# TensorE's recurrence unrolled and padded, with the second inner state's key scores and softmax moved

## The edit

On TensorE the loop of 4 rounds is written out, 10 small bfloat16 matmuls whose result nobody reads stand ahead of it, and one stands in each chunk. a1 moves from behind the a0 of the next chunk to the end of its own chunk, behind the second spread `xs`. `sums(0)` moves from the end of a chunk to the next one, behind a0, cut in two halves. VectorE takes the maximum and subtraction of the second state's softmax (xmax, xsub) first in a chunk, and ScalarE its exponential (e2) right behind the two copies. SyncE's load of the next key block waits for a0 in place of a1. The loops of the other engines stay.

```diff
@@ -872,6 +872,12 @@
             mm.then_inc(st_pe.mark("rates"), 1)
             phase_a_done(pe)
 
+            def keep_busy(count):
+
+                for _ in range(count):
+                    pe.matmul(bank[4][:, 0:2 * KT * KEYS], identb[:], mask_sb[:, 0:2].rearrange("p a b -> p (a b)"), start=True, stop=True)
+
+            keep_busy(10)
             pe.wait_ge(st_dve.sem, st_dve.at(0, "in"))
             pe.transpose(bank[3][:, 3 * P:4 * P], w_in_now, ident[:]).then_inc(st_pe.mark("turn"), 1)
             pe.wait_ge(st_dve.sem, st_dve.at(0, "out"))
@@ -894,9 +900,10 @@
                         mm = pe.matmul(dst[j * NST:(j + 1) * NST, x], by_tile(pb)[:, j, x], rows[:, j * PP + x], start=True, stop=True)
                 return mm
 
-            def sums(j):
-
-                return pe.matmul(bank[RUN_BANKS[j]][:], causal, kv[:, j], start=True, stop=False, skip_group_check=True)
+            def sums(j, part=None):
+
+                cols = slice(0, 512) if part is None else slice(part * 256, (part + 1) * 256)
+                return pe.matmul(bank[RUN_BANKS[j]][:, cols], causal, kv[:, j, cols], start=part != 1, stop=False, skip_group_check=True)
 
             def add_state(js, w_out, parts=range(INNER)):
 
@@ -917,33 +924,36 @@
             grid = lambda t, n: t.rearrange("p (x n) -> p x n", n=n)
             pe.wait_ge(st_dve.sem, st_dve.at(0, "x1"))
             pe.wait_ge(st_pool.sem, st_pool.at(0, "no_kv"))
+            pe.wait_ge(st_pool.sem, st_pool.at(0, "no_k"))
+            scores(grid(bank[2][:, 3 * P:4 * P], CHUNK), st_in1, kq_blk[1][:, :, :, 0, BLOCK - CHUNK:BLOCK], range(JJ)).then_inc(st_pe.mark("no_x"), 1)
             sums(1)
-            sums(0)
-            with pe.Fori(0, ROUNDS) as n:
+            for n in range(ROUNDS):
                 dve, pool, act, mine = re_dve, re_pool, re_act, re_pe
                 for i in range(CPR):
                     c = n * CPR + i
                     buf, now = i // CPB, slice(i % CPB * CHUNK, (i % CPB + 1) * CHUNK)
-                    past, then = (i - 1) % CPR // CPB, slice((i - 1) % CPB * CHUNK, ((i - 1) % CPB + 1) * CHUNK)
                     if i % CPB == 0:
                         pe.wait_ge(blk_loaded[buf], 16 * 3 * JJ * (n + 1))
                     every, before_last = range(JJ), w_out_2[(i - 1) % 2]
                     pe.wait_ge(dve.sem, dve.before(c, "xi"))
                     pe.wait_ge(act.sem, act.before(c, "xi"))
                     scores(grid(bank[0][:, 0:2 * P], 2 * CHUNK), st_in2, kq_blk[buf][:, :, :, :, now], every).then_inc(mine.mark("a0"), 1)
-                    scores(grid(bank[2][:, 3 * P:4 * P], CHUNK), st_in1, kq_blk[past][:, :, :, 0, then], every).then_inc(mine.mark("a1"), 1)
+                    pe.wait_ge(act.sem, act.before(c, "rv3"))
+                    pe.wait_ge(pool.sem, pool.before(c, "kv0"))
+                    sums(0, 0)
                     for t, name in enumerate(("rawk", "rawq")):
                         pe.wait_ge(act.sem, act.at(c, name))
                         mm = pe.transpose(bank[1][:, t * P:(t + 1) * P], a_copy[:, t], ident[:])
                     mm.then_inc(mine.mark("traw"), 1)
+                    pe.wait_ge(act.sem, act.at(c, "e2"))
+                    pe.transpose(bank[2][:, 2 * P:3 * P], e_2, ident[:]).then_inc(mine.mark("te2"), 1)
+                    sums(0, 1)
                     pe.wait_ge(act.sem, act.at(c, "e1"))
                     pe.transpose(bank[0][:, 3 * P:4 * P], e_1, ident[:]).then_inc(mine.mark("te1"), 1)
 
                     pe.wait_ge(act.sem, act.before(c, "rv2"))
                     pe.wait_ge(pool.sem, pool.before(c, "kv2"))
                     sums(2)
-                    pe.wait_ge(act.sem, act.at(c, "e2"))
-                    pe.transpose(bank[2][:, 2 * P:3 * P], e_2, ident[:]).then_inc(mine.mark("te2"), 1)
                     add_state((0, 1), before_last).then_inc(mine.mark("r01"), 1)
 
                     pe.wait_ge(rows_loaded[i % 2], 16 * 2 * JJ * (n * (CPR // 2) + i // 2 + 1))
@@ -979,6 +989,7 @@
                     add_state((2, 3), before_last, (0, 1))
                     pe.wait_ge(act.sem, act.at(c, "eb1"))
                     pe.transpose(bank[1][:, 3 * P:4 * P], e_b[:, 1], ident[:]).then_inc(mine.mark("tb1"), 1)
+                    keep_busy(1)
                     pe.wait_ge(dve.sem, dve.at(c, "xb0"))
                     pe.wait_ge(act.sem, act.at(c, "xb0"))
                     updates(grid(bank[3][:, 0:PP * ROW17], ROW17), pb_in[0], k_rows[i % 2], every).then_inc(mine.mark("pb0"), 1)
@@ -993,11 +1004,15 @@
                     sums(1)
                     pe.wait_ge(dve.sem, dve.at(c, "wi"))
                     pe.transpose(bank[1][:, 0:P], w_in_now, ident[:]).then_inc(mine.mark("ti"), 1)
-                    pe.wait_ge(act.sem, act.at(c, "rv3"))
-                    pe.wait_ge(pool.sem, pool.at(c, "kv0"))
+                    pe.wait_ge(dve.sem, dve.at(c, "xs"))
+                    pe.wait_ge(act.sem, act.at(c, "xs"))
+                    scores(grid(bank[2][:, 3 * P:4 * P], CHUNK), st_in1, kq_blk[buf][:, :, :, 0, now], every).then_inc(mine.mark("a1"), 1)
+
+            for e, js in enumerate(((0, 1), (2, 3))):
+                if e == 0:
+                    pe.wait_ge(re_act.sem, re_act.at(CHUNKS - 1, "rv3"))
+                    pe.wait_ge(re_pool.sem, re_pool.at(CHUNKS - 1, "kv0"))
                     sums(0)
-
-            for e, js in enumerate(((0, 1), (2, 3))):
                 if e == 1:
                     pe.wait_ge(re_act.sem, re_act.at(CHUNKS - 1, "rv2"))
                     pe.wait_ge(re_pool.sem, re_pool.at(CHUNKS - 1, "kv2"))
@@ -1386,6 +1401,8 @@
                     for t, name in enumerate(("rawk", "rawq")):
                         src = bank[0][:, 0:2 * P].rearrange("p (g s l) -> p s g l", g=GG, s=2)[:, t]
                         act.activation(a_copy[:, t].rearrange("p (g l) -> p g l", g=GG), src, ACT.Copy).then_inc(mine.mark(name), 1)
+                    act.wait_ge(dve.sem, dve.at(c, "xsub"))
+                    act.activation(e_2, e_2, ACT.Exp, scale=attn).then_inc(mine.mark("e2"), 1)
                     act.wait_ge(dve.sem, dve.at(c, "osq"))
                     out_log().then_inc(mine.mark("oln"), 1)
                     act.wait_ge(dve.sem, dve.at(c, "asub"))
@@ -1394,8 +1411,6 @@
                     out_exp().then_inc(mine.mark("orstd"), 1)
                     act.wait_ge(dve.sem, dve.at(c, "ksub"))
                     act.activation(bank[1][:, 0:2 * P], e_k, ACT.Exp).then_inc(mine.mark("ek"), 1)
-                    act.wait_ge(dve.sem, dve.at(c, "xsub"))
-                    act.activation(e_2, e_2, ACT.Exp, scale=attn).then_inc(mine.mark("e2"), 1)
                     act.wait_ge(pe.sem, pe.at(c, "te1"))
                     spread(pb_1, bank[0][:, 3 * P:4 * P]).then_inc(mine.mark("x1"), 1)
                     act.wait_ge(pe.sem, pe.at(c, "te2"))
@@ -1960,6 +1975,13 @@
                 for i in range(CPR):
                     c = n * CPR + i
 
+                    dve.wait_ge(pe.sem, pe.before(c, "a1"))
+                    if i == 0:
+                        dve.wait_ge(st_pe.sem, st_pe.at(0, "no_x"))
+                    dve.tensor_reduce(m_x, x_now, AX.X, ALU.max).then_inc(mine.mark("xmax"), 1)
+                    dve.wait_ge(mine.sem, mine.at(c, "xmax"))
+                    dve.wait_ge(pe.sem, pe.before(c, "te2"))
+                    dve.tensor_tensor(eights(e_2, CHUNK), x_now, over(m_x, CHUNK), ALU.subtract).then_inc(mine.mark("xsub"), 1)
                     dve.wait_ge(pool.sem, pool.before(c, "o2"))
                     out_sum(o_rstd, o_unit).then_inc(mine.mark("osq"), 1)
                     dve.wait_ge(act.sem, act.at(c, "rawk"))
@@ -1969,12 +1991,8 @@
                     dve.tensor_tensor(eights(e_1, CHUNK), a_now, over(m_a, CHUNK), ALU.subtract).then_inc(mine.mark("asub"), 1)
                     dve.wait_ge(pe.sem, pe.at(c, "traw"))
                     dve.tensor_reduce(m_k, turned, AX.X, ALU.max).then_inc(mine.mark("kmax"), 1)
-                    dve.tensor_reduce(m_x, x_now, AX.X, ALU.max).then_inc(mine.mark("xmax"), 1)
                     dve.wait_ge(mine.sem, mine.at(c, "kmax"))
                     dve.tensor_tensor(eights(e_k, INNER), turned, over(m_k, INNER), ALU.subtract).then_inc(mine.mark("ksub"), 1)
-                    dve.wait_ge(mine.sem, mine.at(c, "xmax"))
-                    dve.wait_ge(pe.sem, pe.before(c, "te2"))
-                    dve.tensor_tensor(eights(e_2, CHUNK), x_now, over(m_x, CHUNK), ALU.subtract).then_inc(mine.mark("xsub"), 1)
 
                     dve.wait_ge(act.sem, act.at(c, "ek"))
                     dve.tensor_reduce(z_k, k_exp, AX.X, ALU.add).then_inc(mine.mark("ksum"), 1)
```

More of the change, by code:

```diff
@@ L303, in adaln_two_layers @@
         lr_loaded = sem("lr_loaded")
-        st_pe = Steps(sem("st_pe"), ["rates", "turn"])
+        st_pe = Steps(sem("st_pe"), ["rates", "turn", "no_x"])
```

(12 more changed lines are left out.)

## The computation

```python
def step(carry, xs):
    W_in, W_out = carry
    q_t, k_t, v_t, lr_t = xs
    k_h = softmax(einsum('blhd,bDhd->blhD', k_t, W_in)) * lr_t[..., 1:]
    q_h = softmax(einsum('blhd,bDhd->blhD', q_t, W_in))
    qk = einsum('bqhD,bkhD->bhqk', q_h, k_h) * mask
    o_t = einsum('bqhD,bDhd->bqhd', q_h, W_out) + einsum('bhqk,bkhd->bqhd', qk, v_t)
    W_out = W_out + einsum('bnhD,bnhd->bDhd', k_h, v_t)
    for _ in range(2):
        g_out = -attn(W_in, k_t, v_t)
        g_in = -attn(W_out, v_t, k_t)
        W_in, W_out = W_in - lr_in * g_in, W_out - lr_out * g_out
    return (W_in, W_out), o_t
_, o = lax.scan(step, (W_in0, W_out0), (qc, kc, vc, lrc))
```

## Baseline

| what | value |
|---|---|
| median of 3 runs | 2547.16 us (2544.31 to 2547.38) |
| the profiled execution's own time | 2548.93 us |
| span of its profile | 2547.1 us |
| busy: PE, DVE, ACT, POOL | 86%, 63%, 61%, 43% |
| stretch 425 to 1240 us (most of the recurrence): PE, DVE, ACT, POOL busy | 621.31, 500.02, 498.39, 526.02 of 815.00 us |
| granted TensorE clock in that stretch | 0.80 |
| matmul records in that stretch | 20205 |
| DMA queue q8, kind instruction | 273 packets, 4.47 MB |

### One profiled run, no edit

The page is one execution under the profiler, slowest core; times in us unless marked ns, Lnnn a source line. Parts: engine busy times, 40 slices in busy tenths (PEclk is TensorE's granted clock), DMA queues, the critical chain, the costliest instruction groups (busy, mean ns, idle before and its releaser), DMA issues.

```text
span 2547.1 us, 88423 instructions
## 1 busy us (share of the span) xinstructions
PE 2187.3 (86%) x32499; PEld 1393.0 (55%) x32499; DVE 1596.5 (63%) x3901; ACT 1565.8 (61%) x4121; POOL 1102.3 (43%) x1221
## 2 busy tenths in 40 slices
PE   7999995877877777777389999999999999999898
PEld 3555542554544545455246566565665656647466
DVE  6888885665665665666247467474774747647465
ACT  6888873665665665666248456484564846648464
POOL 1221222665666666666523333444233442334323
PEclk9999997787897887878699999999999999999999
DMA  6555556222322323221321231212313122130120
GB/s 203 166 171 156 162 160 163 53 65 64 84 66 65 69 67 78 52 67 38 95 79 42 74 75 43 74 34 74 75 43 87 28 72 69 43 97 4 40 50 18
DMA packets 387244, 201.52 MB, mean 79 GB/s; under 512 B 257376, under 2 KB 372704, under 8 KB 386800
## 3 DMA queue, kind: packets, MB, share of 16 engines
q1 hardware_dynamic: 386800, 195.65, 28.9%
HBM read 101.67 MB, written 69.27 MB: 67 GB/s over the span
## 4 chain that ended last, share of the span: by engine, by line
PE 48%; DVE 16%; issue 15%; ACT 15%; POOL 2%; SPq 2%; DMA 1%; DVEq 1%; ACTq 1%; POOLq 0%
PE psum L1035 11%; ACT arena L1554 8%; DVE arena L1846 6%; PE psum L1128 4%; PE psum L899 4%; PE psum L887 3%; PE psum L894 3%; PE psum L1087 3%; PE psum L1095 3%; ACT arena L1353 3%; PE psum L907 2%; PE psum L1201 2%; PE psum L1067 2%; PE psum L1164 2%; DVE arena L1855 1%
## 5 line engine op out<-in xcount | busy, mean ns | idle before, releaser
L1780 POOL TENSOR_TENSOR arena<-arena 128x400 f32<-128x400 f32 x256 | 218.8, 855 | 483.3 <-DVE arena L2205 483.3
L1353 ACT ACTIVATE arena<-psum,scan_sb 64x128 f32<-64x128 f32 x1152 | 311.5, 362 | 122.4 <-PE psum L964 60.4
L1554 ACT ACTIVATE arena<-psum,arena 128x100 f32<-128x100 f32 x1024 | 271.0, 368 | 6.8 <-DVE arena L2197 6.7
L1846 DVE SCALAR_TENSOR_TENSOR arena<-psum,taps_sb,arena 128x511 f32<-128x511 f32 (+2 forms) x288 | 212.3, 747 | 54.4 <-ACT arena L1253 47.6
L808 PE MATMUL psum<-arena,w_in_sb 128*128 128x512 f32 x512 | 229.7, 597 | 1.0 <-ACT arena L1246 1.0
L1925 DVE TENSOR_TENSOR arena<-psum,scan_sb 64x512 f32<-64x512 f32 x290 | 190.2, 674 | 31.7 <-PE psum L995 18.3
L899 PE MATMUL psum<-arena,scan_sb 128*128 128x512 f32 x264 | 194.7, 829 | 3.8 <-issue 2.0
L894 PE MATMUL psum<-arena 128*32 128x17 f32 x10240 | 140.3, 196 | 64.5 <-issue 39.6
L1596 POOL TENSOR_TENSOR arena<-arena 128x512 f32<-128x512 f32 x64 | 80.8, 1275 | 263.9 <-ACT arena L1279 263.9
L1673 POOL TENSOR_TENSOR arena<-arena 128x512 f32<-128x512 f32 x128 | 133.9, 1068 | 131.7 <-ACT arena L1408 118.6
L2197 DVE TENSOR_REDUCE arena<-psum 128x4 f32<-128x400 f32 x256 | 146.4, 573 | 59.1 <-PE psum L1151 49.1
(11 more groups left out here) (223 smaller groups left out, 4706.9 us busy)
## 6 DMA issues: line engine op xcount, KB each, us to landing
arena<-arena SPq DMA_DIRECT2D x144, 128.0 KB
arena<-x SPq DMA_DIRECT2D x32, 512.0 KB, 3.9
arena<-gates_d SPq DMA_DIRECT2D x112, 128.0 KB, 4.0
v_rows_d<-arena SPq DMA_DIRECT2D x64, 136.0 KB
k_rows_d<-arena SPq DMA_DIRECT2D x64, 136.0 KB
arena<-k_rows_d SPq DMA_DIRECT2D x128, 68.0 KB, 2.0
arena<-v_rows_d SPq DMA_DIRECT2D x128, 68.0 KB, 2.1
v_d<-arena SPq DMA_DIRECT2D x32, 256.0 KB, 4.3
```

Source lines behind the costliest of these rows:

```text
L1353: ins = act.activation(dst.rearrange("p (t x a) -> p t x a", x=PP, a=INNER)[upper, :, x], src.rearrange("p (t a) -> p t a", a=INNER)[upper ...
L1554: act.activation(c_soft[s][:, f % 2, u], sc, ACT.Exp, bias=c_max[s][:, u:u + 1]).then_inc(c_act.mark(f"exp{s}{f}u{u}"), 1)
L1780: pool.tensor_tensor(soft, soft, c_rec[s].unsqueeze(2).broadcast_to([P, 4, KEYS]), ALU.mult).then_inc(c_pool.mark(f"prob{s}{f}"), 1)
L1846: ins = dve.scalar_tensor_tensor(out=a_acc[:, t, j:TOK], in0=bank[2 + t][:, 0:TOK - j], scalar=taps_sb[:, t % KT, col:col + 1], in1=a_acc[ ...
```

## Expected

The prediction took the recurrence as bound by a chain from engine to engine and by TensorE running out of instructions, with no engine full. Terms 9 + 33 + 13 = 55 us gave 2492 us, between 2440 and 2545 us.

## Timing with the edit

Run time went down by 3.3%.

The changed kernel takes 2463.52 us (median; 2457.74 to 2469.07), the kernel before 2547.27 us in the same measurements: ratio 0.9668, 95% interval 0.9634 to 0.9701, 84 us less. The forecast was 2492 us. First the page of the changed kernel: its head, TensorE's row and the queue of kind instruction.

What follows compares the result with a forecast made beforehand.

Steps and rivals of the forecast that it cites:

- e2: ScalarE's exponential of the second state's softmax: 0.29 us leaves ahead of the spreads, against some 0.15 us ahead of the first exponential.
- What bounds the recurrence: Recurrence: no engine full, a chain between engines; TensorE out of instructions inside bursts, 92.2 us in 69 stops.
- The turns of a round: Three turns inside the recurrence: writing out TensorE's loop drops the jump back, 3 us each, about 9 us gained.
- The block ends: TensorE's bursts: chunks of one length fix the instruction block ends; if some lie in waits, 40% of 83 us goes, 33 us.
- The softmax ahead of the copies: Second state's softmax leaves the chain between copies and first spread: net 0.4 us a chunk, 13 us in 32.
- The moved key scores (a1): End of a chunk on TensorE: a1 falls in the wait for the last spread and costs nothing.
- The way to the other side: Block ends fixed inside bursts in every chunk: about 2680 us, half of that 2610 us; chance of slower 0.14.

## Looking back

### Why the prediction was right in its direction and too small

**The main cause.** More than half of the gain comes from where the ends of TensorE's instruction blocks fall. Every chunk now has 1280 instructions, five blocks of 256, and in nearly every chunk TensorE stops once for long, in the burst of the first updates, where it stopped at changing places before. A stop is idle time in which it waits for nothing that the profile shows: 63 us of them in the recurrence in place of 98. The old order, written out and padded to 1280 instructions with idle ones, took 2500.94 us (ratio to the kernel before 0.9837, 0.9821 to 0.9853). Written out without the padding it took 2548.44 us (0.9998, 0.9983 to 1.0013). So 44 to 47 of the 84 us are the blocks (44 against the kernel before in its own measurements, 47 against the loop written out alone). The changed kernel with its block ends moved by half a block, by 128 idle instructions once ahead of the recurrence, chunk length and work unchanged, took 2607.59 us, with three stops in each chunk and 140.5 us of stops; 12 us of the difference are the 128 instructions themselves. The Trainium skill (Runtime: NRT & Kernel Launch, section Instruction fetch mechanics) states that instructions are refilled in 16 KiB blocks of 256 and that the cost of crossing a boundary is mostly hidden. On the first the traces agree (16.4 KB a packet; 128 instructions moved the stop by 64 records); on the second the measurement decides otherwise, with 63 to 140 us of stops in a recurrence of 680 to 820 us.

**What bounds the recurrence: right.** The prediction took the stops on "issue" as TensorE out of instructions, with everything waiting behind it. The kernel with its ends half a block away stops at three of the five places that the instruction count gives, and with the loop only written out the stop moved by 7 instructions a chunk, as the count has it; that bears it out. The length of a stop was misread: 92.2 us in 69 stops are 1.3 us each, not 2 to 3.

**The turns of a round, 9 us: too small, and not a gain by itself.** In the kernel before, a chunk across a turn lasts 30.9 us and the others 24.1 us; in the changed one 23.4 and 21.7 us. What a turn adds fell from 6.9 to 1.7 us, some 16 us in three turns. But with only the loop written out the kernel took 2548.44 us: its block ends wandered through the chunks, and it had 106 us of stops in place of 98 in the kernel before.

**The block ends, 33 us: the stops fell by less, and the reason given failed.** The stops fell by 35 us, but 12.6 of these stood at the three turns, so some 22 us remain where 33 were forecast. The prediction expected some ends to lie in waits. They do not: by the count the changed kernel's other four ends lie ahead of a running sum and inside the outer scores, the inner updates and the moved key scores, and cost little, while that in the first updates costs 1.9 us a chunk. Why some ends stop TensorE and others do not was not settled. That 44 to 47 us for blocks and turns still came near the 42 that were forecast is luck: what a stop costs beyond its own length was left out of the sum, as the granted clock often falls behind it. From the loop written out alone to the padded one TensorE's stops in the recurrence fell by 41 us, and its busy time for the same work by 33 us, at a clock of 0.84 in place of 0.80 (written out alone first; the padded one's profiled execution was the fastest of its five):

```profile
436.00:1207.70 771.70, 597.90 (x19541) 400.69 (x19531) 475.56 (x1397) 476.69 (x1588) 499.59 (x590) 0.80 0.28 65
```
```profile
435.30:1146.40 711.10, 565.37 (x19537) 375.67 (x19531) 475.30 (x1395) 474.05 (x1585) 495.41 (x587) 0.84 0.31 70
```

In one chunk of the changed kernel, the stop itself and the two stretches after it (columns: stretch, its length, busy us and records of PE, PEld, DVE, ACT, POOL, granted TensorE clock, DMA share, GB/s):

```profile
810.70:812.38 1.68, 0.04 (x4) 0.00 (x1) 0.47 (x2) 0.87 (x2) 1.68 (x2) 1.00 0.00 0
812.38:814.40 2.02, 2.02 (x88) 1.89 (x87) 1.24 (x5) 0.00 (x0) 1.94 (x3) 0.54 0.10 22
814.40:816.40 2.00, 2.00 (x6) 0.79 (x4) 1.76 (x6) 1.41 (x6) 1.84 (x4) 0.62 0.30 74
```

After 1.68 us of nothing TensorE runs for 4 us at 0.54 to 0.62, and is back at 1.00 from 816.4 on. In the kernel before, a stop of 2.2 us was followed by 0.50 to 0.60 for the next 10 us. Not every stop does that: behind one of 1.96 us, a few us earlier, the clock stayed at 1.00 (first row):

```profile
1011.10:1013.90 2.80, 2.27 (x15) 1.15 (x15) 1.84 (x6) 1.75 (x7) 2.64 (x4) 1.00 0.56 142
...
1015.20:1017.40 2.20, 0.00 (x1) 0.00 (x1) 0.11 (x1) 0.31 (x1) 0.42 (x1) 0.79 0.00 0
1017.40:1020.10 2.70, 2.47 (x30) 1.69 (x30) 2.04 (x6) 1.47 (x6) 0.18 (x1) 0.50 0.00 0
1020.10:1023.80 3.70, 3.32 (x136) 2.95 (x136) 1.46 (x5) 2.08 (x6) 3.54 (x4) 0.50 0.02 4
1023.80:1027.40 3.60, 3.59 (x14) 1.34 (x6) 2.25 (x6) 2.26 (x8) 3.44 (x5) 0.60 0.05 14
```

**The softmax ahead of the copies, 13 us: the size was near by luck, the path was another.** With block ends fixed and no dummies, the new order took 2484.81 us and the old one 2500.94 us, 16 us less. The prediction had the second state's softmax leave the chain between the copies and the first spread. But the first updates did not wait for the spreads: in none of the 32 chunks of the kernel before did TensorE stand idle ahead of them. They start when TensorE has finished the running sum and its state part (L907), which ends at 1006.73 us in the chunk below; the first spreads were done by about 1006.5 us:

```profile
1005.57 1.16 PE L907 MATMUL psum<-arena,scan_sb 32*128 32x128 f32 x16
...
1006.65 0.74 PE L894 MATMUL psum<-arena 128*32 128x17 f32 x64
```

What the softmax did hold up was TensorE ahead of that state part, at the transpose of e2. In the kernel before (first row) and in the old order padded to whole blocks (second: transpose of e1, third: of e2) TensorE waited there for ScalarE's exponentials:

```profile
PE psum L946 <- ACT arena L1398: 8.5, 16, 0.7
```
```profile
PE psum L945 <- ACT arena L1398: 14.0, 31, 0.6
...
PE psum L951 <- ACT arena L1404: 8.6, 22, 0.8
```

In the new order, with and without dummies, no wait at these two transposes is left. From the transposes of the copied scores to the transposes of the outputs it takes 8.1 us a chunk without dummies and the old one 8.2, although both halves of `sums(0)` now stand in it. So the waits for the softmax were filled with the moved sum; the stretch itself hardly became shorter. The two profiled executions are only 7 us apart (spans of 2488.7 and 2481.8 us), so their traces do not show where the 16 us lie. Which of the moved pieces earns them was not taken apart, and the order was measured as a gain only with the block ends fixed: with 1296 instructions a chunk the new order took 2562.94 us, part of it the cost of the 16 added instructions.

**The moved key scores (a1), nothing: held.** They run in the wait for the last spread. Behind them, in a chunk of the new order without dummies, TensorE still waits 0.32 us for ScalarE's spread before the scores of the next chunk (a0):

```profile
805.42 1.08 PE L892 MATMUL psum<-arena 128*32 128x32 f32 x64 [0.32 <-ACT arena L1372]
```

**The dummy matmuls, left out of the sum: 21 to 23 us.** The prediction listed no term for them. With the dummy in each chunk replaced by idle instructions, the same count and the same places of the ends, the kernel took 2484.81 us (all dummies replaced) and 2495.87 us (those in the chunks alone), against 2463.52 us. Without the dummies TensorE waits 0.7 us on average ahead of the inner updates. In one chunk without the dummy in that wait it did them and the sum behind them at 0.53 and 0.50 of the clock; in one with it, at 1.00. The clock was below 1.00 in the inner updates of 22 of 32 chunks without the dummy and of 7 with it. This is the term that made 84 us out of a forecast of 55: 44 to 47 for blocks and turns where 42 were forecast, 16 for the order where 13 were, 21 to 23 where none was.

**The way to the other side: the place of the ends was the right danger, the price was met by luck.** The prediction gave 2680 us for block ends fixed inside bursts, from two and a half stops of 3 us a chunk, and 2610 us for half of that; the kernel with its ends half a block away took 2607.59 us. It had three stops a chunk of 1.5 us on average, 4.5 us a chunk and not 7.5; the lower clock behind them, 0.74 in the recurrence, was not in the price.

### What to carry to other kernels

In a long program of many short instructions, count the instructions of a repeated section and see where the block ends fall: the same work in whole blocks took 2463.52 us with the ends at one place and 2607.59 us with them half a block away, and 128 instructions ahead of it were enough to move it from one to the other. So compare two orders of work only with the block ends held at the same places. Writing the loop out was no gain by itself here, and a short dummy matmul in a wait paid by the clock.

### What was not expected of the hardware

Of five block ends a chunk, one stopped TensorE for long in the changed kernel and three with the ends half a block away, for up to 2.5 us. In the chunks compared a single dummy matmul of 0.33 us in a wait held the granted clock at 1.00 where it otherwise fell to 0.53 behind a wait of 0.57 us, and the dummies were worth about 1% of the kernel. A named releaser may hide such a stop: 0.81 us ahead of a running sum, put down to GpSimd's work, stood at a block end by the count; that reading is inferred.
